# Flamingo block with FP4 feed-forward on eight cores: GpSimd's division with contiguous words, queries from fp16 halves

**Trace summary.** How to read it: one execution, slowest core, us unless ns; L and a number is a source line. 1 busy time by engine, 2 the same in 40 slices (tenths; PEclk the granted TensorE clock), 3 DMA queues, 4 the chain that set the end, 5 groups by cost and what they waited for, 6 DMA issues and landing times.

```text
span 238.5 us, 3071 instructions; the slowest of 8 cores (232.5 to 238.5 us)
## 1 busy us (share of the span) xinstructions
PE 181.0 (76%) x984; PEld 106.2 (45%) x984; DVE 133.1 (56%) x249; ACT 90.5 (38%) x221; POOL 168.5 (71%) x146
## 2 busy tenths in 40 slices
PE   0499949889999972199698696496790692999994
PEld 0389926466765542064243342142340451455551
DVE  2222554876799975585663864439516636504352
ACT  2533034665284755443432233241142333142230
POOL 1436687880119399969899979998999997446630
PEclk9999977965599998579999999799798697699999
DMA  6999999258040422270341133224912433400013
GB/s 150 283 309 279 306 213 221 69 116 174 0 76 16 123 53 88 61 162 1 88 89 46 23 65 89 87 69 88 176 23 44 86 72 66 89 0 0 0 47 132
DMA packets 54080, 24.32 MB, mean 102 GB/s; under 512 B 37296, under 2 KB 52144, under 8 KB 53552
## 3 DMA queue, kind: packets, MB, share of 16 engines
q1 hardware_dynamic: 54064, 24.12, 42.5%
HBM read 14.42 MB, written 1.05 MB: 65 GB/s over the span
## 4 chain that ended last, share of the span: by engine, by line
POOL 40%; PE 33%; issue 13%; DMA 5%; DVE 4%; ACT 4%; SPq 1%; POOLq 0%; DVEq 0%; ACTq 0%
POOL w_word L319 21%; PE ps L669 8%; POOL early L319 8%; PE ps L695 8%; DMA w_raw<-w_all_dram 5%; PE ps L392 5%; PE ps L644 4%; PE ps L608 4%; POOL early L345 4%; PE ps L627 2%; POOL w_upper L503 2%; POOL w_size L513 2%; PE ps L603 2%; POOL x L537 1%; ACT probabilities L758 1%
## 5 line engine op out<-in xcount | busy, mean ns | idle before, releaser
L319 POOL TENSOR_TENSOR w_word<-w_raw,w_inverse 128x1024 f16<-128x1024 f32 (+2 forms) x18 | 79.6, 4423 | 4.1 <-DVE w_inverse L854 3.7
L669 PE MATMUL ps<-wgu,fx_hi 128*128 128x512 f16 (+1 forms) x192 | 55.9, 374 | 0.0
L737 ACT ACTIVATE w_word<-w_word 128x1024 f16<-128x1024 f16 (+2 forms) x18 | 17.8, 986 | 64.9 <-POOL w_word L319 64.9
L695 PE MATMUL ps<-wd,projections 128*128 128x512 f16 x132 | 33.5, 408 | 9.3 <-ACT keys L803 5.7
L669 PE MATMUL ps<-wgu,fx_lo 128*128 128x512 f16 (+1 forms) x96 | 35.9, 374 | 0.0
L319 POOL TENSOR_TENSOR early<-probabilities,h_inverse 128x512 f16<-128x512 f32 (+1 forms) x12 | 28.2, 2348 | 3.1 <-DVE h_inverse L312 2.9
L669 PEld LDWEIGHTS ps<-wgu,fx_hi 128*128 128x128 f16 x192 | 19.5, 102 | 18.8 <-issue 2.3
L392 PE MATMUL ps<-ident,early 128*128 128x128 f32 x60 | 10.8, 307 | 22.3 <-POOL early L345 14.0
L695 PEld LDWEIGHTS ps<-wd,projections 128*128 128x128 f16 x132 | 13.5, 104 | 26.7 <-issue 10.6
L392 PE MATMUL ps<-ident,probabilities 128*128 128x128 f32 x80 | 15.6, 338 | 11.7 <-ACT probabilities L713 9.4
L846 DVE TENSOR_REDUCE w_peak<-w_raw 128x64 f32<-128x1024 f32 (+2 forms) x18 | 20.0, 1110 | 6.4 <-DMA w_raw<-w_all_dram 4.8
(11 more groups left out here) (81 smaller groups left out, 290.2 us busy)
## 6 DMA issues: line engine op xcount, KB each, us to landing
w_raw<-w_all_dram SPq DMA_DIRECT2D x30, 256.0 KB, 3.6
projections<-proj_dram SPq DMA_DIRECT2D x2, 1024.0 KB, 10.2
early<-proj_dram SPq DMA_DIRECT2D x2, 1024.0 KB, 10.6
x<-x_dram SPq DMA_DIRECT2D x2, 512.0 KB, 4.8
out_dram<-xn SPq DMA_DIRECT2D x4, 256.0 KB, 2.2
w_raw<-w_all_dram SPq DMA_DIRECT2D x4, 192.0 KB, 3.2
context<-ctx_t_dram SPq DMA_DIRECT2D x1, 256.0 KB, 10.9
context<-mask_dram SPq DMA_DIRECT2D x1, 256.0 KB, 11.7
```

The costliest lines, as they stand in the source:

```text
L319: nc.gpsimd.tensor_tensor(by_place(qu["word"][:, k % 2], n), blocked(src, n), per_block(qu["inverse"][:, k % DEPTH], n), ALU.mult).then_in ...
L669: last = nc.tensor.matmul(ps[:, bank, 0:n * P], a[:, t, c, :], wgu[:, side, u0:u0 + n, part, c], start=(c == 0 and first), stop=(c == DC - ...
L695: last = nc.tensor.matmul(down_bank(i), a[:, t, u0 + u, :], units[:, :, part, u], start=(u == 0 and a is ht_hi and part == 0), stop=(u == ...
L737: nc.scalar.activation(word, word, ACT.Copy, scale=GRID / UNIT).then_inc(wqu["coded"], 1)
```

**Starting point.**

| | before |
|---|---|
| time, median of 3 (range) | 240.05 us (239.63 to 241.3) |
| the profiled execution's own time | 240.25 us |
| span of its slowest core (2) | 238.5 us |
| spans of all cores | 232.5 to 238.5 us |
| granted TensorE clock, mean, core 2 | 0.883 |
| TensorE busy | 181.0 us (76%) |
| VectorE busy | 133.1 us (56%) |
| ScalarE busy | 90.5 us (38%) |
| GpSimd busy | 168.5 us (71%) |
| the chain of waits that ended last, by engine | GpSimd 40%, TensorE 33% |
| GpSimd's division of weights, 18 times | 79.6 us |
| GpSimd's division of activations, 16 times | 38.0 us |

**Reference program.**

```python
def fp4_quant_dequant(x):                      # blocks of 16 along the last dim
    xb = x.reshape(shape[:-1] + (shape[-1] // 16, 16))
    scale = jnp.maximum(jnp.max(jnp.abs(xb), axis=-1, keepdims=True) / 6.0, 1e-12)
    xn = xb / scale
    idx = jnp.searchsorted(_MID, jnp.abs(xn))  # grid 0, .5, 1, 1.5, 2, 3, 4, 6
    return (_GRID[idx] * jnp.sign(xn) * scale).reshape(shape)

def fp4_linear(x, w):
    return jnp.einsum('bsk,nk->bsn', fp4_quant_dequant(x), fp4_quant_dequant(w))

# x (2, 2048, 512), ctx (2, 128, 512), 16 heads of 32, hidden size 1408; all fp32
def attention(q, k, v, mask):
    qh, kh, vh = proj(q, w_q), proj(k, w_k), proj(v, w_v)
    s = jnp.where(mask == 0, -1e9, einsum('bhqd,bhkd->bhqk', qh, kh) / sqrt(32))
    return heads_joined(softmax(s) @ vh) @ w_o.T

def ffn(x):
    h = silu(fp4_linear(x, w_gate)) * fp4_linear(x, w_up)
    return fp4_linear(h, w_down)

x = x + tanh(g_xattn) * attention(layernorm(x), ctx, ctx, mask)
x = x + tanh(g_ffn) * ffn(layernorm(x))
```

**Change tried.**

`divide` multiplies the same values; it now walks its operands in the order of the output, so that the words are written contiguously, with the source read at a step of 4 elements and the inverses of neighbouring blocks read one after another. Before, it walked the source in its own order and scattered the words. The queries' weight and the turned rows are each split into two fp16 halves: ScalarE writes the upper one, VectorE the rest. A query takes three fp16 products for each of the 4 chunks of the contraction in place of one fp32 product. The weight's halves lie in the space of `wd`, so the first chunk of the down weights is turned only when the queries are done. The orders of all five engines are new; the diff shows GpSimd's in full and the beginnings of three others.

```diff
@@ -34,6 +34,7 @@
 NEG = -1e30
 W_SCALE = 2.0 ** 5
+WQ_SCALE = 2.0 ** 8
 H_SCALE = 2.0 ** 4
 Q_SCALE = 1.0 / float(HD) ** 0.5
@@ orders: the start of PE's, ACT's and DVE's, and GpSimd's whole
 PE_ORDER = """
-turn_x*3 query turn_x query*2 key query key query key query key query scores query scores turn_p value turn_p*3 scores
-weigh_v scores turn_p*2 scores turn_p*2 turn_inverses scores weigh_v turn_p turn_inverses turn_p project_out turn_p scores
...
+turn_x*2 query*2 turn_x query turn_x key query key*3 query scores query scores query turn_p value turn_p*3 scores query
+scores weigh_v turn_p turn_inverses turn_p scores turn_p*2 scores turn_p turn_inverses weigh_v turn_p project_out turn_p
...
 ACT_ORDER = """
-x_normal*2 xt_copy x_normal xt_copy x_normal xt_copy q_copy xt_copy w_coarse q_copy w_code q_copy tanh_gates q_copy w_coarse
-q_copy w_code q_copy w_coarse k_copy w_code q_copy w_coarse exps q_copy exps w_code exps v_copy exps p_copy w_coarse p_copy
...
+x_normal*2 xt_hi wq_hi xt_hi wq_hi*3 x_normal*2 q_copy*2 xt_hi w_coarse q_copy tanh_gates w_code xt_hi q_copy w_coarse
+k_copy q_copy w_code w_coarse exps q_copy w_code exps q_copy exps p_copy exps v_copy w_code p_copy w_coarse*2 q_copy exps
...
 DVE_ORDER = """
-x_stats*2 x_moments*2 x_stats*2 x_moments*2 w_peak w_inverse w_level mask_bias w_hi constants w_peak w_lo w_inverse w_peak
-w_inverse w_level w_hi w_lo w_peak w_level w_inverse maxima*2 sums maxima w_peak maxima sums w_hi w_inverse sums p_copy w_lo
...
+x_stats*2 x_moments*2 x_stats*2 x_moments*2 xt_lo wq_lo xt_lo wq_lo*2 w_peak wq_lo w_inverse xt_lo mask_bias constants
+w_level w_peak w_hi xt_lo w_inverse w_peak w_lo w_inverse maxima w_level maxima w_peak sums maxima w_hi maxima sums
...
 POOL_ORDER = """
-x_rstd*2 w_upper w_divide w_fine w_upper w_divide w_fine w_upper w_divide w_fine w_upper w_divide w_fine w_upper w_divide
-w_fine spread_inverses*2 w_upper*2 w_divide w_fine ffn_rstd spread_inverses ffn_rstd x_divide w_upper w_divide w_fine
-x_rescale w_divide ffn_rstd w_fine spread_inverses w_upper x_divide*2 x_rescale w_divide w_fine ffn_rstd w_upper x_rescale
-x_divide h_divide x_rescale w_divide h_divide w_fine h_rescale w_upper h_rescale h_divide h_rescale w_upper w_divide w_upper
-w_divide w_upper h_divide w_divide h_divide add_down h_rescale w_fine w_upper w_fine*2 w_upper w_fine w_divide w_fine
-w_upper add_down w_fine w_divide h_divide h_rescale w_fine w_upper w_divide add_down w_divide h_rescale h_divide w_fine
-w_divide h_divide h_rescale add_down h_rescale h_divide h_rescale h_divide add_down*2 h_rescale h_divide h_rescale add_down
-h_divide add_down h_rescale
+x_rstd*2 w_upper w_divide w_fine w_upper w_divide w_upper w_fine w_divide w_fine w_upper w_divide w_upper w_fine w_divide
+w_fine w_upper spread_inverses w_fine w_divide spread_inverses w_upper ffn_rstd spread_inverses x_divide ffn_rstd x_rescale
+x_divide w_divide spread_inverses w_upper w_fine ffn_rstd x_rescale w_divide w_upper x_divide w_fine ffn_rstd x_rescale
+x_divide h_divide x_rescale w_fine h_rescale h_divide w_upper w_divide h_rescale w_divide w_fine w_upper h_divide w_upper
+w_divide h_rescale w_divide w_fine w_upper w_fine w_divide w_fine w_upper h_divide*2 h_rescale*2 w_upper add_down w_divide
+w_fine h_divide add_down w_upper h_rescale w_divide w_fine w_divide add_down w_fine h_divide w_upper h_divide add_down
+w_upper h_rescale w_fine h_rescale w_divide h_divide w_divide h_divide w_fine h_rescale*2 add_down h_divide add_down
+h_rescale add_down h_divide add_down h_rescale
@@ -188,12 +188,14 @@
         W = DC * D
         (wk, wv), (x_word, x_level, xf, h_word, h_level, hf) = pieces(
             "early", [(W, F32)] * 2, [(D, F16), (ODD * D // FP4_BLOCK, F16), (2 * D, F32)] * 2)
+        wq_hi, wq_lo = (wd[:, i * DC * D:(i + 1) * DC * D].rearrange("p (c n) -> p c n", n=D) for i in (0, 1))
         (q, wq, wo), (ht_hi, ht_lo) = pieces("projections", [(W, F32)] * 3, [(NT * HID // 2, F16)] * 2)
         (xt, prob, pt), (silu, h) = pieces("probabilities", [(W, F32)] * 3, [(2 * D, F32)] * 2)
         (k_t, v), (down_part,) = pieces("keys", [(DC * KEYS, F32), (D, F32)], [(2 * D, F32)])
         (ctx, mask_raw), (den_t, ot) = pieces("context", [(DC * KEYS, F32), (NT * KEYS, I32)], [(D, F32), (D, F32)])
         wk, wv, wq, wo = (a.rearrange("p (c n) -> p c n", n=D) for a in (wk, wv, wq, wo))
-        xt, q, prob, pt = (a.rearrange("p (c n) -> p c n", n=D) for a in (xt, q, prob, pt))
+        q, prob, pt = (a.rearrange("p (c n) -> p c n", n=D) for a in (q, prob, pt))
+        xt_hi, xt_lo = (xt[:, i * W // 2:(i + 1) * W // 2].bitcast(F16).rearrange("p (c n) -> p c n", n=D) for i in (0, 1))
         k_t, ctx, mask_raw, den_t, ot = (a.rearrange("p (c n) -> p c n", n=P) for a in (k_t, ctx, mask_raw, den_t, ot))
         ht_hi, ht_lo = (a.rearrange("p (t u n) -> p t u n", t=NT, n=P) for a in (ht_hi, ht_lo))
         x_word, x_level, xf, h_word, h_level, hf, silu, h, down_part = (
@@ -232,6 +234,7 @@
         k_done, v_done, k_copied, v_copied = sem("k_done"), sem("v_done"), sem("k_copied"), sem("v_copied")
         stats_step, moments_ready, rstd_step, shift_ready = sem("stats_step"), sem("moments_ready"), sem("rstd_step"), sem("shift_ready")
         xn_ready = sem("xn_ready")
+        wq_hi_done, wq_split, xt_split = sem("wq_hi_done"), sem("wq_split"), sem("xt_split")
         x_turned, x_copied, q_done, q_copied = sem("x_turned"), sem("x_copied"), sem("q_done"), sem("q_copied")
         scores_ready, max_ready, exp_done = sem("scores_ready"), sem("max_ready"), sem("exp_done")
         p_turned, p_used, summed = sem("p_turned"), sem("p_used"), sem("summed")
@@ -280,13 +283,9 @@
             return a[:, 0:n].rearrange("p (c b l) -> p c b l", c=BLOCK, l=RUNS)
-        def by_place(a, n):
-
-            return a[:, 0:n].rearrange("p (c l b) -> p c b l", c=BLOCK, l=RUNS)
-
         def per_block(small, n):
-            return small[:, 0:n // FP4_BLOCK].unsqueeze(1).unsqueeze(3).broadcast_to([P, BLOCK, n // FP4_BLOCK, RUNS])
+            return small[:, 0:n // FP4_BLOCK].unsqueeze(1).unsqueeze(2).broadcast_to([P, BLOCK, RUNS, n // FP4_BLOCK])
         def places(a, n):
@@ -316,7 +315,8 @@
             pool.wait_ge(qu["inverted"], k + 1)
             if k >= 2:
                 pool.wait_ge(taken, k - 1)
-            nc.gpsimd.tensor_tensor(by_place(qu["word"][:, k % 2], n), blocked(src, n),
+            nc.gpsimd.tensor_tensor(qu["word"][:, k % 2, 0:n].rearrange("p (c l b) -> p c l b", c=BLOCK, l=RUNS),
+                                    blocked(src, n).rearrange("p c b l -> p c l b"),
                                     per_block(qu["inverse"][:, k % DEPTH], n), ALU.mult).then_inc(qu["divided"], 1)
         def code(act, qu, k, codes, n):
@@ -416,6 +416,8 @@
                 def turn_w(k):
                     sp.wait_ge(w_hi_done, k + 1)
                     sp.wait_ge(w_split, k + 1)
+                    if CHUNKS[k][0] == 2 and CHUNKS[k][1] == 0:
+                        sp.wait_ge(q_done, 2 * DC)
                     n = 2 * CHUNKS[k][3] * CHUNKS[k][4]
                     sp.dma_start_transpose(w_target(k), w_halves[:, k % 2, 0:n]).then_inc(w_turned[k % 2], 16)
@@ -554,17 +556,19 @@
                 def query(j):
                     i, m = divmod(j, DC)
-                    if j == 0:
-                        pe.wait_ge(wq_loaded, 16)
+                    if i == 0:
+                        pe.wait_ge(wq_split, m + 1)
                     if m == 0:
-                        pe.wait_ge(x_copied, (i + 1) * NT // 2)
+                        pe.wait_ge(xt_split, (i + 1) * NT // 2)
                     if j % 2:
                         bank_free(pe, x_bank, x_before, "query", j)
                     elif j:
                         pe.wait_ge(q_copied, j - 1)
                     part, rows = slice(m * P, (m + 1) * P), slice(i * ROWS // 2, (i + 1) * ROWS // 2)
                     for c in range(DC):
-                        last = nc.tensor.matmul(ps[:, q_bank(j), 0:ROWS // 2], wq[:, c, part], xt[:, c, rows], start=(c == 0), stop=(c == DC - 1))
+                        for w, a, first in ((wq_hi, xt_hi, True), (wq_hi, xt_lo, False), (wq_lo, xt_hi, False)):
+                            last = nc.tensor.matmul(ps[:, q_bank(j), 0:ROWS // 2], w[:, c, part], a[:, c, rows], start=(c == 0 and first),
+                                                    stop=(c == DC - 1 and w is wq_lo))
                     last.then_inc(q_done, 1)
                 def key(m):
@@ -593,7 +597,7 @@
                         pe.wait_ge(const_ready, 5)
                         pe.wait_ge(bias_ready, 1)
                         pe.wait_ge(k_copied, 1)
-                        pe.wait_ge(x_copied, NT)
+                        pe.wait_ge(xt_split, NT)
                     if pair == 0:
                         pe.wait_ge(q_copied, DC * (2 * t // NT + 1))
                     banks = (2 * pair, 2 * pair + 1)
@@ -713,15 +717,20 @@
```

(64 more changed lines are left out.)

**Outcome.** New time over old: 0.819, so faster.

The kernel after takes 196.72 us (median of 9 runs, 196.24 to 197.31) against 240.68 us before (median of 10 runs, 239.63 to 246.21): a ratio of 0.819, 95% interval 0.817 to 0.822. In some executions, whatever the kernel, some cores had a granted clock near 0.85 and the time was some per cent longer; kernels are compared by their other executions, which leaves one each for the kernel with the division alone and for the one with the old walk and contiguous words.

The account below looks back on a forecast made before the run. The prediction took GpSimd to set the pace over the kernel's second half, with the division its largest item. From 240 us it subtracted 19 us for the divisions and 2 us for the queries: 219 us, range 206 to 238 us.

Parts of the forecast that it names:

- the division's gain: GpSimd's divisions in the feed-forward stretch from 84 to 200 us: about 22 us saved, 19 us counted in the kernel's time.
- First mis-sized term: GpSimd's division of 1024 elements: falls from 4.7 to 3.2 to 3.4 ns an element, so 3.4 us for a chunk.
- Second mis-sized term: Divisions behind 84 us: some 75 us of about 118 us, where a saving of 30% is about 22 us.
- The queries: Query matmuls on TensorE: fp16 products take about 10.4 us instead of 15.1 us; 2 us counted after splitting and overlap.
- The orders: New instruction orders of the engines: no gain in the sum, named only among the costs if the division gains nothing.
- The other side: GpSimd's division: reading at a 16-byte step costs as much as scattered writing, 243 us; slower by over 1% given 0.09.
- The end of the kernel: The last 38 us: TensorE's own work, claimed to stay as it is.

**Why the change gained twice what was predicted.**

**The main cause of the 44 us is the price of writing scattered 2-byte words on GpSimd.** With that one instruction changed and everything else as before, the kernel took 203.3 us (before 240.7); with the old one put back into the new kernel it took 236.5 us (after 196.7). An instruction over 1024 values took 4.8 us with its words scattered and 2.0 us with the same walk and its words in a row. (That walk and the contiguous read below put the values into another order, so these two kernels compute something else, with the same instructions.) The real change keeps the words' order right by walking the source at a 16-byte step, which costs 0.5 us, and by reading the inverses one after another, which together with the longer rows makes 0.35 us (2361 against 2009 ns): 2.9 us. The prediction was right about the engine, the instruction and the direction, and put the division's gain at 19 us where it was 37 us alone (33 to 36 us against the kernel before on the same chip) and 40 us in the new kernel. It reckoned a saving of 30% on 75 us of divisions, about 22 us, and let 19 us of them, 0.86 of each, reach the end.

**First mis-sized term: the price.** The prediction took 3.2 to 3.4 ns a value, between the old 4.7 and the 2.3 to 2.5 ns of neighbouring instructions over 512 values. It was 2.8 ns, so GpSimd's divisions fell from 117.6 to 70.8 us, by 40% and not by 30%. It had left room for the read's step, which exists but is smaller, and took its lower end from instructions of half the size: with a contiguous read the division takes 2.5 ns a value over 512 values (1280 ns) and 2.3 ns over 1024 (2361 ns). On this the Trainium skill, "GPSIMD Engine Reference", section "Performance pitfalls for Q7 kernels", says that reads with a step of over 8 bytes take about half as long again; here the division with such a read for one of its two operands takes 22% longer than without (2879 against 2361 ns), the same direction with a smaller size. The Trainium skill, "SBUF — State Buffer", section "Door 1: The DMA port swizzle", says of accesses in general that each one that leaves a 16-byte line pays. By it the read at 16 bytes and the words 128 bytes apart would both pay for every value; here they cost 0.5 and 2.8 us for 1024 values, and no run separates the lines from other reasons.

**Second mis-sized term: the work to which the saving applies.** The prediction counted only the divisions behind 84 us, as some 75 us, and put those ahead of 84 us at nothing. Already in the trace of the kernel before 28 of the 34 divisions, 88.7 us, begin behind 84 us on core 2, and 28.9 us stand ahead. Those ahead count too. Four kernels that differ only in the division give the rate:

| division of 1024 values | all divisions | kernel | TensorE's waits for a GpSimd result, slowest core |
|---|---|---|---|
| 4.83 us | 117.4 us | 236.5 us | 24.3 us |
| 2.88 us | 70.8 us | 196.7 us | 7.6 us |
| 2.36 us | 58.5 us | 187.8 us | 1.6 us |
| 2.01 us | 50.0 us | 185.8 us | 0.4 us |

The first 46.6 us of GpSimd work bring 39.8 us (0.85 each), the next 12.3 bring 8.9 (0.72), the last 8.5 bring 2.0 (0.24, from one execution). So the forecast's rate came out, but for all the divisions: 40% of 117.4 us at 0.85 is the 40 us. TensorE stops waiting for GpSimd only after some 50 us of gain. Two things had been left out:

- *The stages ahead of the feed-forward hang on GpSimd too*, though TensorE is nearly full there. ScalarE has the copies of the queries and the steps of the weight chunks in one list and waited 28.1 us for divided chunks from 14 to 104 us; with the new division alone it waited 10.1 us. The first scores no longer wait 3.3 us for such a copy, the two last results that GpSimd owes the attention and the feed-forward come sooner (TensorE stood 9.9 us for them and now 5.6 us), and the feed-forward began 13 us earlier (98.9 to 85.6 us on one core each; 10 to 15 us earlier on cores 2 to 5, each compared with itself). In the softmax stretch between, only 1.5 us were won.
- *TensorE's own time is not fixed.* Its busy time fell from 176.1 us (core 1 before) to 165.3 us (core 3, new division alone) with the same matmuls, while its mean granted clock rose from 0.903 to 0.965. Before, the clock was 0.74 from 84 to 104 us, where TensorE worked only half the time; with the shorter division it was busy throughout and had 0.93. So of the 37.6 us by which that span shortened, 10.8 us are faster matmuls and 26.8 us are idle time. This pair has the shortest of four cores on the new side; over those four cores TensorE's busy time is 164.5 to 170.3 us, over the eight cores before 174.5 to 181.0 us. That the shorter waits caused the better clock follows from the order of events and was not tried apart from them.

**The queries.** They were counted at 2 us. With fp32 queries put back alone the kernel took 197.3 us, 0.6 us more, which is hardly above the scatter of single executions. The saving in a group of products was put at 0.59 us and was 0.42 us (1.89 to 1.47 us), 3.4 us for the eight. The halves add 4.9 us to VectorE and 1.7 us to ScalarE, and the first gate and up product began at 83.0 to 87.2 us over the eight cores with the halves and at 84.0 to 87.6 us without: what TensorE saves is nearly all lost again before the feed-forward.

**The orders.** They were put at nothing in the sum, without a reason, and are the third step that failed. Alone, with old division and old queries, they took 235.9 us, a difference from before (236.1 and 239.3 us on the same chip) that cannot be told from none. With the new division and fp32 queries they took the kernel from 203.3 to 197.3 us, about 6 us. This rests on one execution of the kernel with the division alone. The gain was 44 us and not 21: of the 23 us between, some 18 us are the division's and 6 us the orders', and the queries take 1.4 us back.

**The other side**, a 16-byte read as dear as the scattered writing, did not come about: 0.5 us against 2.8 us for 1024 values. The end of the kernel, which was to stay, did: from TensorE's last wait for GpSimd to the end it is 36.7 us before and 35.9 us after.

**What to carry to other kernels.**

On an engine that sets the pace, look at the pattern of the *output* first: compare the ns per value of the instruction with its neighbours that write contiguously, and if it costs twice as much, as here, try the walk turned round, even if the read gets the stride. In a kernel with fixed lists an engine's slowness is also felt where it looks idle, because another engine's list stands before its results; follow the chain of waits over the whole span, and expect that TensorE's own busy time may fall too when its gaps close (by 10.8 us on the cores compared here). Splitting an fp32 product into fp16 halves moves work to the engines that split; here it saved 3.4 us of products and was worth 0.6 us. And orders that bring nothing beside one bottleneck can bring something once it is gone (6 us here).

**What the runs showed of the hardware.**

- GpSimd, multiplication of 1024 fp32 values a partition into fp16: 4.8 us with the words 128 bytes apart, 2.0 us in a row with unit reads and each inverse used four times in turn, 2.4 us with a fresh inverse for each value, 2.9 us when one source is also read at 16 bytes. The scattered words alone are 58% of the 4.8 us.
- The addition of two fp32 tiles of 512 values stayed at 1.27 to 1.28 us (2.5 ns a value) throughout, as much as the multiplication of 512 values into contiguous fp16 with unit reads and a fresh inverse for each (1.28 us). Over 1024 values that multiplication takes 2.36 us, 2.3 ns a value: the price per value read from the shorter instruction was too high for the longer one.
